# A two-layer graph network on one core: eight places in place of four for the gathered rows of the edge stage

### Which function is being tuned?

```python
s = node_feats[:, :32] @ W_up_s * inv
v = einsum('nui,uw->nwi', node_feats[:, 32:].reshape(n, 32, 3), W_up_v) * inv
h = silu(edge_feats @ A1 + b1)
h = silu(h @ A2 + b2)
w0, w1, w2, w3 = split(h @ A3, 4, axis=1)
ss, vs = s[sender], v[sender]
y_s, y_v = edge_attrs[:, :1], edge_attrs[:, 1:4]
out_s0 = ss * y_s * w0
out_s3 = einsum('eui,ei->eu', vs, y_v) / R3 * w3
out_v1 = ss[:, :, None] * y_v[:, None, :] * w1[:, :, None]
out_v2 = vs * y_s[:, :, None] * w2[:, :, None]
mji = concatenate([out_s0, out_s3, out_v1, out_v2], axis=1)
message = segment_sum(mji, receiver, num_nodes) / 10.0
out = message @ W_out (scalars and vectors apart)
x = layernorm(x + out)
```

### What was edited?

The tile `sender` gets eight places in place of four, and the semaphores of the gathers become eight, one for each place. GpSimd then waits for the message of eight half groups back, in place of four. All else stays.

```diff
+PLACES = 8
...
-        sender = sb("sender", [P, 4, HALF, P])
+        sender = sb("sender", [P, PLACES, HALF, P])
...
-        e_gather = [sem(f"e_gather{i}") for i in range(4)]
+        e_gather = [sem(f"e_gather{i}") for i in range(PLACES)]
...
-                        if hg >= 4:
-                            pool.wait_ge(e_msg, hg - 3)
+                        if hg >= PLACES:
+                            pool.wait_ge(e_msg, hg - PLACES + 1)
                         for j in range(HALF):
                             tile = hg * HALF + j
                             pool.indirect_dma_start(
-                                out=sender[:, hg % 4, j, :], out_offset=None, in_=t["table"],
+                                out=sender[:, hg % PLACES, j, :], out_offset=None, in_=t["table"],
                                 in_offset=bass.IndirectOffsetOnAxis(ap=src_index[:, tile:tile + 1], axis=0),
-                            ).then_inc(e_gather[hg % 4], 16)
+                            ).then_inc(e_gather[hg % PLACES], 16)
...
-                        row = sender[:, hg % 4, tiles].rearrange("p j (k u) -> p j k u", k=4)
+                        row = sender[:, hg % PLACES, tiles].rearrange("p j (k u) -> p j k u", k=4)
...
-                        dve.wait_ge(e_gather[hg % 4], 16 * HALF * (hg // 4 + 1))
+                        dve.wait_ge(e_gather[hg % PLACES], 16 * HALF * (hg // PLACES + 1))
...
-                        pool.dma_reset(range(e_gather[0].num, e_gather[3].num + 1))
+                        pool.dma_reset(range(e_gather[0].num, e_gather[PLACES - 1].num + 1))
```

### Where does the old version spend its time?

The page is one execution under the profiler, slowest core; times in us unless marked ns, Lnnn a source line. Parts: engine busy times, 40 slices in busy tenths (PEclk is TensorE's granted clock), DMA queues, the critical chain, the costliest instruction groups (busy, mean ns, idle before and its releaser), DMA issues. The chain is left out here.

```text
span 2688.7 us, 32629 instructions
## 1 busy us (share of the span) xinstructions
PE 2129.8 (79%) x10173; PEld 1629.6 (61%) x10173; DVE 1597.6 (59%) x3607; ACT 1495.1 (56%) x4706; POOL 1590.3 (59%) x1673
## 2 busy tenths in 40 slices
PE   6688888888888888888777787787777787877776
PEld 4577667767677676666645555555555555555554
DVE  4667566566666666666735555555455555566556
ACT  4555544454555455545455666566556656565665
POOL 5566666666666666666255665565565565656663
PEclk8899988999999999999977888888887888878788
DMA  6566666656666665656211111111111111112111
GB/s 241 175 194 185 192 197 192 172 169 180 177 176 180 176 176 169 175 173 181 66 42 46 46 45 45 45 46 43 46 42 45 45 43 46 48 37 78 43 44 42
DMA packets 118698, 299.97 MB, mean 112 GB/s; under 512 B 29058, under 2 KB 42604, under 8 KB 118524
## 3 DMA queue, kind: packets, MB, share of 16 engines
q0 software_dynamic: 90912, 263.36, 33.8%
q1 hardware_dynamic: 27612, 34.51, 3.8%
HBM read 278.50 MB, written 19.26 MB: 111 GB/s over the span
## 5 line engine op out<-in xcount | busy, mean ns | idle before, releaser
L862 POOL DMA_INDIRECT sender<-table,src_index x832 | 787.1, 946 | 558.8 <-issue 285.5
L318 POOL DMA_INDIRECT shared<-gates,seq_index x784 | 744.1, 949 | 449.3 <-issue 207.6
L984 ACT ACTIVATE bank<-bank,attr 128x64 f32<-128x64 f32 x3328 | 703.8, 370 | 1.7 <-DVE msg L1032 0.9
L562 ACT ACTIVATE bank<-bank,bias 128x512 f32<-128x512 f32 (+1 forms) x624 | 377.7, 634 | 453.9 <-PE bank L396 333.7
L386 PE MATMUL bank<-ident,shared 128*128 128x128 f32 x3136 | 457.4, 288 | 185.4 <-DVE h_lo L700 131.8
L386 PEld LDWEIGHTS bank<-ident,shared 128*128 128x128 f32 x3136 | 390.4, 149 | 273.3 <-DVE h_lo L700 160.7
L928 PE MATMUL bank<-msg,select 128*128 128x256 f32 x1664 | 515.6, 455 | 2.6 <-DVE msg L1040 2.6
L1029 DVE TENSOR_TENSOR side<-sender,bank 128x192 f32<-128x192 f32 x416 | 146.6, 353 | 549.5 <-ACT bank L984 382.8
L896 PEld LDWEIGHTS bank<-a,h 64*128 64x128 f32 x1664 | 237.5, 217 | 351.8 <-issue 242.2
L896 PE MATMUL bank<-a,h 64*128 64x128 f32 x1664 | 280.5, 317 | 160.3 <-ACT bank L984 111.3
L928 PEld LDWEIGHTS bank<-msg,select 128*128 128x128 f32 x1664 | 351.2, 226 | 76.5 <-issue 8.7
(11 more groups left out here) (119 smaller groups left out, 2387.5 us busy)
## 6 DMA issues: line engine op xcount, KB each, us to landing
sender<-table,src_index POOLq DMA_INDIRECT x832
gates<-shared SPq DMA_DIRECT2D x49, 256.0 KB
shared<-gates,seq_index POOLq DMA_INDIRECT x784
feats<-attr_in SPq DMA_DIRECT2D x13, 256.0 KB
x<-x_t_in SPq DMA_DIRECT2D x12, 256.0 KB
table<-up SPq DMA_DIRECT2D x12, 256.0 KB, 2.3
out<-shared SPq DMA_DIRECT2D x9, 256.0 KB
shared<-x_t_in SPq DMA_DIRECT2D x3, 704.0 KB, 9.1
```

The lines of the kernel that those rows point to most:

```text
L318: pool.indirect_dma_start(out=rows[:, k % SLOTS, j, :], out_offset=None, in_=t["gates"], in_offset=bass.IndirectOffsetOnAxis(ap=seq_index[ ...
L562: act_e.activation(candidate[:, k % 2, 0:width] if gate == 2 else values, values, ACT.Tanh if gate == 2 else ACT.Sigmoid, bias=bias2[:, ga ...
L862: pool.indirect_dma_start(out=sender[:, hg % 4, j, :], out_offset=None, in_=t["table"], in_offset=bass.IndirectOffsetOnAxis(ap=src_index[: ...
L984: last = act_e.activation(wy[:, j, :, k, :], w[:, 2 * i + j, :, min(k, 1), :], ACT.Copy, scale=attr[:, k, tile:tile + 1])
```

### How fast was the old version?

| | |
|---|---|
| time, median of 3 | 2718.57 us (2708.3 to 2721.7) |
| profiled execution, its own time | 2690.39 us |
| profiled execution, span | 2688.7 us |
| busy PE, DVE, ACT, POOL | 2129.8, 1597.6, 1495.1, 1590.3 us |
| L862, the gathers of the edge stage | x832, 787.1 us busy, 946 ns each; 558.8 us idle before them |
| L984, scaling on ScalarE | x3328, 703.8 us busy, 370 ns each |
| L928, sums on TensorE | x1664, 515.6 us busy, 455 ns each |
| first and last gather of the edge stage | 1340.6 and 2658.5 us |

### What happened to the run time?

Change in run time: +0.53%.

The changed kernel took 2727.8 us (median of 31 runs, 2698.2 to 2743.1) against 2708.3 us (2696.9 to 2728.0, 31 runs) for the kernel before on the same chips. The medians lie 19.5 us apart. The ratio of the fast runs alone is 1.0053 with a 95% interval of 1.0034 to 1.0072, which is a cost of about 14 us. The profiled execution took 2709.35 us, its span is 2707.7 us.

The account below looks back on a forecast made before the run. The prediction took the edge stage to be held by the other engines, with VectorE waiting 352.2 us for ScalarE's scaling, not by GpSimd's gathers. The change adds 0 us on the path, giving 2,717 us, range 2,699 to 2,733 us.

Parts of the forecast that it names:

- GpSimd waits for the path; the path doesn't wait for GpSimd.: Edge stage: GpSimd waits 251.0 us for messages, all four places full; only one instruction waited for a gather, once, 17.0 us.
- The rows came four half groups early, so a longer lead brings nothing.: Edge stage: rows gathered some 15 us before VectorE's use; 5.0 us of gathers per half group against 6.4; four places suffice.
- The sum on the path is 0 us: Whole change: only GpSimd's wait at the edge stage's start goes, adding 0 us; the time stays at about 2,717 us.
- The 16 earlier gathers: Start of the edge stage: some 16 gathers issued earlier, about 20 us of issue, then the same rate as before.
- The strongest way to slower: Edge stage: earlier burst or shifted phase lengthens ScalarE's unnamed waits 6%, adding 18 us, 2,736 us; slower by over 0.5%: 0.11.
- ScalarE's unnamed waits: Edge stage: ScalarE waits 160.1 + 140.8 = 300.9 us, in 89 waits, for a releaser the profile can't name ("remote").

### Why was the prediction wrong?

The main cause: while GpSimd issues indirect gathers back to back, ScalarE's instructions come more slowly and what the other engines wait for comes late, and eight places let GpSimd issue 16 more gathers ahead, here in one run of 40 at the opening of the edge stage. The 16 take 16 x 1.25 = 20.0 us, and VectorE's messages fell behind by 20.7 us (the thirteenth came 96.0 us after the first in place of 75.3). The time went from 2708.3 to 2727.8 us, ratio 1.0053 (1.0034 to 1.0072). With the places left at eight and the wait set back to four half groups, the ratio to the kernel before was 0.9988 (0.9954 to 1.0021).

The prediction was that nothing changes, 2,717 us. That 2727.8 us lies within its 2,699 to 2,733 us is luck: the kernel before took 2708.3 us beside it, and not the 2718.57 us of the three runs known before. On these, the same ratio would have given 2,733 us, the edge of the range.

Point by point:

- **"GpSimd waits for the path; the path doesn't wait for GpSimd."** By semaphores this is right and stayed right: one wait of VectorE for a gather before (17.0 us) and one after (16.9 us). As a reading of the path it is the step that failed, since from it the prediction took GpSimd's time to be free. With no gathers after the first eight half groups the kernel ran at 0.824 of the time before. The path does not wait for what GpSimd delivers; it suffers from what GpSimd does.
- **The rows came four half groups early, so a longer lead brings nothing.** Right: no run with a longer lead was faster. That the depth costs nothing as such also held as far as single traces tell: in a kernel whose lead grew from four to eight over the first 32 half groups the distance to the kernel before was 20.5 us at message 41 and 20.2 us at message 65. At the end it was 25.5 us, but a kernel with a lead of four throughout had drifted by 17.7 us there.
- **"The sum on the path is 0 us."** The 16 earlier gathers were seen and put at about 20 us of GpSimd's time, and that time was taken as free. It is the mis-sized term: put at nothing on the path, it measured 20.7 us there. Ten places, with eight gathers more, cost another 9.8 us, and a kernel whose lead jumped from four to eight at half group 100 lost 21 to 24 us there. With the lead growing in steps, in runs of no more than 16 gathers, the 16 cost 20.5 us.
- **Part is probably given back at the end, which was not foreseen.** GpSimd is finished four half groups sooner, so more of the last messages run without gathers beside them. From message 201 to 208 the traces with a lead of four show 37.3 and 39.6 us, those with eight 33.1, 33.2 and 32.7 us, the one with ten 30.8 us. A cost of 20 us less some 5 us given back is near the 14 us that the ratio stands for. Single traces drift by up to 18 us over the stage, so this sum is argued and not shown.
- **The strongest way to slower** (the earlier burst makes ScalarE's unnamed waits longer, plus 18 us, 2,736 us) came closest: it named the earlier burst and nearly the right size, and was given a chance of 0.11. (2,717 + 18 is 2,735, not 2,736.) But it put the cost down to 6% more of ScalarE's unnamed waits. The cost is one block at the opening, where ScalarE's scalings came every 1.40 us and TensorE waited 18.96 us for them; from 1400 us on the unnamed waits were 294.0 us after and 300.9 us before.
- **ScalarE's unnamed waits, 300.9 us from 1400 to 2600 us, were counted but not explained.** They stood before ScalarE's SiLUs in 89 cases, with a signal that came 1.5 to 10.9 us after the modelled end of their matmul. With the same bytes sent by plain transfers from SyncE none of them was left from 1400 to 2200 us, and the ratio was 0.815. Together they come second among the waits of that stretch, after VectorE's 352.2 us for ScalarE, and they came with GpSimd's gathers.

The Trainium skill, "DMA: Bandwidth & Descriptors", section "SWDGE vs HWDGE vs iDMA", says that for a transfer issued on GpSimd a core of that engine computes the descriptors and writes them to rings, while hardware makes those of a transfer issued on SyncE. The runs are in keeping with that: equal bytes, 1328.8 us from first to last message with the one and 865.9 us with the other.

What stays open is by which path the gathers hold up the other engines, and whether it is their signals or the work itself that comes late. No run took that apart. Nor is it shown which part of a gather does it: the run with plain transfers changed the issuing engine, the kind of transfer and the order of the rows together. Nor was it tried whether fixed pauses between gathers would soften it; the kernel whose lead grew in steps had no run of more than 16 gathers, and its ratio was still 1.0058. Part of the 18% in the run without gathers and in the one with plain transfers may be TensorE's clock, which stood at 1.00 there from 1600 to 2000 us, with TensorE busy 390 of 400 us, against 0.82 to 0.86 in the stage before. From message 61 to 121 a half group took 4.15 us there and 6.33 us in the kernel before, and TensorE's busy time in it was 4.05 us against 4.92 us. So through TensorE's busy time the clock can be at most 0.9 of these 2.2 us.

### What carries over to other kernels?

A deeper ring pays only where the consumer waits for the producer; where the producer waits for places, look at what it will do with the freedom. Gathers issued by GpSimd were not free work on an idle engine here. Those issued ahead cost the others about their issue time, 1.25 us each. Over the whole stage a gather cost some 0.6 us (2794.0 less 2303.1 us for 800 gathers left out, an estimate). So keep the lead no longer than the landing needs. Waits that the profile can't name, whose matmul ended microseconds earlier, are worth one run with the suspect's work left out; here that run showed 18%, the change under study half a per cent.

### What did the runs show of the hardware?

In a run of 40 indirect gathers of 128 rows of 512 bytes, issued by GpSimd without a pause, ScalarE's small instructions came every 1.40 us in place of every 0.20 us from some 20 us into the run. In a run of 32 in the middle of the stage a signal of TensorE came 18.6 us after ScalarE was free for it. There the engines ran on for about ten us before they stood (10.00 us of TensorE's work from 1960 to 1970 us, then 1.49). Plain transfers of the same size from SyncE, at 68 GB/s against 52 to 54 GB/s in these runs of gathers, did nothing of the kind. The gathers themselves took 0.94 to 1.06 us each on GpSimd in all the traces, so nothing in GpSimd's own rows gives the contention away.
